# Adding the gathered rows on VectorE instead of by an identity product in the edge stage of a graph network

**Profile.** How to read it: one execution, slowest core, us unless ns; L and a number is a source line. 1 busy time by engine, 2 the same in 40 slices (tenths; PEclk the granted TensorE clock), 3 DMA queues, 4 the chain that set the end, 5 groups by cost and what they waited for, 6 DMA issues and landing times. The chain is left out here.

```text
span 4151.5 us, 82516 instructions
## 1 busy us (share of the span) xinstructions
PE 3412.7 (82%) x24382; PEld 2362.3 (57%) x24383; DVE 1681.2 (40%) x4670; ACT 1377.7 (33%) x4208; POOL 852.0 (21%) x927
## 2 busy tenths in 40 slices
PE   5888889999989988978999999996776666656566
PEld 2345556777744444436999999883444444334344
DVE  6766667777602100024421111233444434334344
ACT  5556667788702200024322211232111111111112
POOL 2000000000010000000000000125666656555553
PEclk8999999999999999988999999997667767777778
DMA  2011212333594789842432222332222222222222
GB/s 60 1 45 61 76 62 92 107 102 113 148 237 99 170 191 230 201 123 60 124 97 80 76 77 69 104 91 58 66 64 64 64 58 62 58 59 60 60 55 54
DMA packets 120056, 381.79 MB, mean 92 GB/s; under 512 B 33166, under 2 KB 74620, under 8 KB 106026
## 3 DMA queue, kind: packets, MB, share of 16 engines
q1 hardware_dynamic: 90958, 324.81, 29.0%
q0 software_dynamic: 25664, 51.90, 5.7%
q10 hardware_dynamic: 3154, 1.60, 0.2%
HBM read 294.59 MB, written 83.62 MB: 91 GB/s over the span
## 5 line engine op out<-in xcount | busy, mean ns | idle before, releaser
L2267 POOL DMA_INDIRECT edge_rows<-src_table,src_idx x784 | 757.7, 966 | 524.3 <-issue 192.7
L684 ACT ACTIVATE build_scaled<-build_lanes,w 128x128 f32<-128x128 bf16 x1132 | 428.5, 405 | 306.4 <-DVE build_lanes L639 273.4
L755 PE MATMUL build_ps<-build_keys,build_scaled 128*128 128x300 bf16 (+1 forms) x2264 | 490.8, 299 | 20.5 <-ACT build_scaled L684 17.8
L639 DVE TENSOR_SCALAR build_lanes<-key_id,lane,one_w 128x128 f32<-128x128 f16 x1132 | 388.2, 343 | 236.1 <-PE build_ps L755 180.0
L2383 PEld LDWEIGHTS edge_ps<-edge_hot,edge_act 128*128 128x128 bf16 x2640 | 209.6, 119 | 445.6 <-DVE edge_hot L2301 264.2
L2383 PE MATMUL edge_ps<-edge_hot,edge_act 128*128 128x125 bf16 x2640 | 244.4, 259 | 249.8 <-DVE edge_hot L2301 149.6
L1107 PE MATMUL prop_ps<-prop_rows,y 125*128 125x500 f32 (+1 forms) x1050 | 408.4, 547 | 43.4 <-DMA prop_rows<-adj_rows 36.6
L747 PE MATMUL build_ps<-build_keys,build_lanes 128*128 128x300 bf16 (+1 forms) x1132 | 344.7, 304 | 87.2 <-DVE build_keys L641 72.7
L641 DVE TENSOR_SCALAR build_keys<-key_id,key,win_base 128x300 bf16<-128x300 f16 (+1 forms) x1132 | 404.7, 357 | 0.5 <-issue 0.2
L2365 PE MATMUL edge_ps<-m_store,edge_hot_t 125*128 x2640 | 267.9, 256 | 163.1 <-issue 130.0
L2413 ACT ACTIVATE edge_act<-edge_left 128x512 bf16<-128x512 f32 x196 | 123.4, 630 | 778.9 <-issue 514.3
(11 more groups left out here) (370 smaller groups left out, 5305.0 us busy)
## 6 DMA issues: line engine op xcount, KB each, us to landing
prop_rows<-adj_rows SPq DMA_DIRECT2D x85, 1367.2 KB
cnt_panels<-build_cnt SPq DMA_DIRECT2D x50, 683.6 KB
adj_rows<-build_adj_t SPq DMA_DIRECT2D x25, 1367.2 KB
n<-cnt_panels SPq DMA_DIRECT2D x40, 683.6 KB
orders_panel<-cnt_panels SPq DMA_DIRECT2D x40, 683.6 KB
edge_dst_row<-dst_rows SPq DMA_DIRECT2D x196, 125.0 KB
h<-cnt_panels SPq DMA_DIRECT2D x20, 683.6 KB
prop_rows<-adj_rows SPq DMA_DIRECT2D x85, 158.7 KB
```

The lines of the kernel that those rows point to most:

```text
L639: v.tensor_scalar(lanes[s][:], g.key_id[:, 0:128], g.lane[:, at], g.one_w3[:, at], ALU.is_equal, ALU.mult).then_inc(s_lanes[s], 1)
L684: a.activation(scaled[s][:], half(lanes[s], 1), ACT.Copy, scale=g.w12[:, bass.ds(t, 1)]).then_inc(s_scaled[s], 1)
L755: last = pe.matmul(ps[:, weight_bank(j), 0:KW[j % 2]], half(scaled[s], i), keys[s][:, 0:KW[j % 2]], start=False, stop=False, skip_group_ch ...
L2267: pool.indirect_dma_start(rows[s][:, i, :], None, dr.table, bass.IndirectOffsetOnAxis(ap=g.src_idx[:, t:t + 1], axis=0)).then_inc(s_rows[s ...
```

**Old kernel.**

- time, median of 3 runs (lowest to highest): 4162.89 us (4159.86 to 4188.67)
- the profiled execution: time, span: 4153.3 us, 4151.5 us
- mean granted clock of TensorE in it: 0.897 of full speed
- busy: TensorE, VectorE, ScalarE, GpSimd: 82%, 40%, 33%, 21%
- indirect gathers (line 2267), start of first and of last: 784, at 2832.7 us and at 4111.4 us

**Computes.**

```python
src, dst = (edge_index[0], edge_index[1])
m_in = jnp.concatenate([h[src], h[dst], edge_attr], axis=1)
msg = jax.nn.relu(m_in @ msg_w1 + msg_b1) @ msg_w2 + msg_b2
agg = jax.ops.segment_sum(msg, dst, num_segments=h.shape[0])
```

**Change tried.** VectorE adds the gathered rows to TensorE's partial sums and writes the result to a buffer in SBUF (`pre`). The identity product is gone; the last product of the edge values now closes the accumulation and raises a new semaphore `s_part`. ScalarE and VectorE make the three parts from `pre`, which VectorE overwrites in place, instead of from PSUM. VectorE raises `s_pre`, so its addition frees the gathered rows. VectorE's order within a slot changes too: the first remainder now comes ahead of the one-hot matrix of a later slot, the second one behind it, and the addition for the slot after next comes last.

```diff
--- before.py
+++ after.py
@@ -2214,7 +2214,7 @@
     with Phase(nc, "edge") as ph:
         rows = [ph.sb(f"rows{s}", [128, GT, D]) for s in range(SLOTS)]
         act = [ph.sb(f"act{s}", [128, 3, W], BF16) for s in range(SLOTS)]
-        left = [ph.sb(f"left{i}", [128, W]) for i in range(2)]
+        pre = [ph.sb(f"pre{i}", [128, W]) for i in range(2)]
         hot = ph.sb("hot", [128, GT * B], BF16)
         hot_t = [ph.sb(f"hot_t{s}", [B, W], BF16) for s in range(SLOTS)]
         dst_row = [ph.sb(f"dst_row{s}", [B, W], I16) for s in range(SLOTS)]
@@ -2228,6 +2228,7 @@
         s_ea = [ph.sem(f"ea{s}") for s in range(SLOTS)]
         s_hot_t = [ph.sem(f"hot_t{s}") for s in range(SLOTS)]
         s_free = [ph.sem(f"free{s}") for s in range(SLOTS)]
+        s_part = [ph.sem(f"part{s}") for s in range(SLOTS)]
         s_pre = [ph.sem(f"pre{s}") for s in range(SLOTS)]
         s_high = [ph.sem(f"high{s}") for s in range(SLOTS)]
         s_left = [ph.sem(f"left{s}") for s in range(SLOTS)]
@@ -2307,32 +2308,47 @@
 
                 blocks.each(s, False, one)
 
-            def parted(r, s):
+            def with_rows(r, s):
+
+                v.wait_ge(s_part[s], r + 1)
+                v.wait_ge(s_rows[s], r * (16 * GT) + 16 * GT)
+                v.tensor_tensor(pre[s % 2][:], ps[:, s, :], rows[s][:].rearrange("p a k -> p (a k)"),
+                                ALU.add).then_inc(s_pre[s], 1)
+
+            def left(r, s):
 
                 v.wait_ge(s_high[s], r + 1)
-                v.scalar_tensor_tensor(left[s % 2][:], ps[:, s, :], 0.0, act[s][:, 0, :], ALU.max,
+                v.scalar_tensor_tensor(pre[s % 2][:], pre[s % 2][:], 0.0, act[s][:, 0, :], ALU.max,
                                        ALU.subtract).then_inc(s_left[s], 1)
+
+            def low(r, s):
+
                 v.wait_ge(s_mid[s], r + 1)
-                v.tensor_tensor(act[s][:, 2, :], left[s % 2][:], act[s][:, 1, :], ALU.subtract).then_inc(s_low[s], 1)
+                v.tensor_tensor(act[s][:, 2, :], pre[s % 2][:], act[s][:, 1, :], ALU.subtract).then_inc(s_low[s], 1)
 
             def round_of(r, last):
+                def ahead(s, n, op, *more):
+                    if s + n < SLOTS:
+                        op(r, s + n, *(False for _ in more))
+                    elif not last:
+                        op(r + 1, s + n - SLOTS, *(True for _ in more))
+
                 for s in range(SLOTS):
                     sums(r, s)
-                    if s + 3 < SLOTS:
-                        turned(r, s + 3, False)
-                    elif not last:
-                        turned(r + 1, s + 3 - SLOTS, True)
-                    if s + 1 < SLOTS:
-                        parted(r, s + 1)
-                    elif not last:
-                        parted(r + 1, 0)
+                    ahead(s, 1, left)
+                    ahead(s, 3, turned, True)
+                    ahead(s, 1, low)
+                    ahead(s, 2, with_rows)
 
             v.memset(ps[:, SUMS, 0:B], 0.0)
-            v.memset(a3.agg_t[:], 0.0)
-            v.wait_ge(s_lane, 2)
+            v.memset(a3.agg_t[:], 0.0).then_inc(s_lane, 1)
+            v.wait_ge(s_lane, 3)
             for s in range(3):
                 turned(0, s, False)
-            parted(0, 0)
+            with_rows(0, 0)
+            left(0, 0)
+            low(0, 0)
+            with_rows(0, 1)
             with v.Fori(0, ROUNDS - 1) as r:
                 round_of(r, False)
                 blocks.advance(r)
@@ -2348,15 +2364,16 @@
             for s in range(SLOTS):
                 pe.sem_inc(s_free[s], 1)
                 pe.sem_inc(s_pre[s], 1)
-                pe.sem_inc(s_left[s], 1)
+
+            def edge_values(s, i, **at):
+                return pe.matmul(ps[:, s, i * 128:(i + 1) * 128], ea_row[s][:, i * 128:(i + 1) * 128], a3.w_parts[:],
+                                 skip_group_check=True, **at)
 
             def inputs(r, s, ahead):
 
-                pe.wait_ge(s_left[s], r + 1)
+                pe.wait_ge(s_pre[s], r + 1)
                 pe.wait_ge(s_ea[s], r * 16 + 16)
-                for i in range(GT):
-                    pe.matmul(ps[:, s, i * 128:(i + 1) * 128], ea_row[s][:, i * 128:(i + 1) * 128], a3.w_parts[:],
-                              start=i == 0, stop=False, skip_group_check=True)
+                edge_values(s, 0, start=True, stop=False)
 
                 def one(d):
                     pe.wait_ge(s_hot_t[s], used[s].next())
@@ -2368,9 +2385,9 @@
                     last.then_inc(s_free[s], 1)
 
                 blocks.each(s, ahead, one)
-                pe.wait_ge(s_rows[s], r * (16 * GT) + 16 * GT)
-                pe.matmul(ps[:, s, :], g.ident[:], rows[s][:].rearrange("p a k -> p (a k)"), start=False, stop=True,
-                          skip_group_check=True).then_inc(s_pre[s], 1)
+                for i in range(1, GT - 1):
+                    edge_values(s, i, start=False, stop=False)
+                edge_values(s, GT - 1, start=False, stop=True).then_inc(s_part[s], 1)
 
             def sums(r, s):
                 pe.wait_ge(s_low[s], r + 1)
@@ -2408,9 +2425,9 @@
             with a.Fori(0, ROUNDS) as r:
                 for s in range(SLOTS):
                     a.wait_ge(s_pre[s], a.snap(r + 2))
-                    a.activation(act[s][:, 0, :], ps[:, s, :], ACT.Relu).then_inc(s_high[s], 1)
-                    a.wait_ge(s_left[s], a.snap(r + 2))
-                    a.activation(act[s][:, 1, :], left[s % 2][:], ACT.Copy).then_inc(s_mid[s], 1)
+                    a.activation(act[s][:, 0, :], pre[s % 2][:], ACT.Relu).then_inc(s_high[s], 1)
+                    a.wait_ge(s_left[s], a.snap(r + 1))
+                    a.activation(act[s][:, 1, :], pre[s % 2][:], ACT.Copy).then_inc(s_mid[s], 1)
 
 
 def update_phase(nc, g, a3, out):
```

**Forecast.** TensorE's turn was taken to set the edge stage's 6.1 us slot; without the identity product GpSimd's 5.0 us gathers bound it, 1.1 us less per slot, 220 us over 196 slots, some 130 counted: 4030 us, range 3930 to 4170.

**After the run.** The kernel now needs 0.75% more time.

The changed kernel took 4199.24 us (median of 10 runs, 4193.3 to 4210.56), the kernel before 4165.43 us beside it (median of 10 runs, 4154.98 to 4188.67). The ratio is 1.0075, with a 95% interval of 1.0055 to 1.0094: 0.75% slower. The profiled execution of the changed kernel has a span of 4199.5 us and a mean granted clock of 0.821, where before had 0.897.

The account below looks back on a forecast made before the run.

Parts of the forecast that it names:

- TensorE's turn: Edge stage: edge values, node products, identity product and sums on TensorE, taken as the loop setting the 6.1 us slot.
- the product's 1.68 us: Edge stage, TensorE: identity product's two passes of 842 ns per slot, taken out, leaving 4.4 us of 6.1.
- The floor of the gathers: Edge stage, GpSimd: four gathers fill 5.0 us and become the floor, 1.1 us less per slot, 220 us over 196.
- VectorE's addition: Edge stage: priced like the same-shape subtraction, 0.69 us, bringing VectorE from 2.5 to 3.2 us per slot, under the gathers.
- the wait for the gather moves into VectorE's order: Edge stage: wait lands ahead of the next one-hot; one reason to count some 130 us of the 220.
- The clock: Edge stage: TensorE may be granted less clock with less to do; one reason to count some 130 us of 220.
- The rival: VectorE's 2.9 us idling hangs on gathers; addition adds 0.69 us per slot, 135 us, near 4298 us; slower by over 1%: 0.17.
- The outcome within 1%: Whole kernel: the time stays within 1% of the kernel before; chance 0.18.

**Why the prediction was wrong.**

**The main cause.** The forecast was 4030 us, between 3930 and 4170; the changed kernel took 4199.24 us, 0.75% more than the kernel before. The slot of the edge stage is paced by GpSimd's gathers, not by TensorE's work. With one gather per slot instead of four the kernel before took 3706.16 us in place of 4140.82; even slots took 3.2 us in place of 6.1, and slots on average 4.2 us in place of 6.5, with all of TensorE's work left in. So taking the identity product from TensorE could gain little: taken out alone, with nothing in its place, it gave a ratio of 0.9896, 42 us. The change then lost more than that, since VectorE, in a new order, frees the rows instead of TensorE. With the product out, a full extra addition on VectorE that nothing waits for left the ratio at 0.9881, while the changed kernel with its addition cut to one column, but its order and signals kept, stood at 1.0054. The step between the two, 1.7% or 69 us (4183.49 less 4114.48), is 0.35 us per slot, and in the profiled executions GpSimd waited 64.3 us longer.

**The step that failed.** The prediction took TensorE's turn as the loop that sets the slot, since VectorE and ScalarE were idle for over half of the time, and so subtracted the product's 1.68 us from the slot's 6.1 us. That subtraction is the wrong one: the 6.1 us were four gathers of 1.25 us and 1.1 us of wait for a signal that came only behind them, at granted clocks of 0.50, 0.72 and 1.00 alike. With the product out the median slot went from 6.13 to 6.07 us only. In a trace this could have been read from the sums' recorded end, 4.26 us ahead of the one instruction that waits for them alone. Over all slots the product's removal was worth 0.22 us per slot and not 1.1 us. The term itself was also priced a little high: the product's passes overlap, and 296.0 us for 196 products are 1.51 us each.

**The floor of the gathers.** It was seen rightly that four gathers fill 5.0 us and that this would be the floor. What was wrong is that the 1.1 us above it are TensorE's work to give: GpSimd's idle time ahead of the gathers fell from 524.3 to 444.0 us with the product out, by 15%, and stood at 529.3 us after the change. There GpSimd went on without a wait (under 0.5 us) to 109 of 195 slots, against 40 before, but waits of over 3 us took it back: 232.8 us instead of 149.8.

**VectorE's addition.** Its price was right, 686 ns against 693 forecast, and so was the view that VectorE had room for it: the extra addition that nothing waits for cost 134.0 us of VectorE and no time. What was passed over is the place of the signal. The prediction named that the wait for the gather moves into VectorE's order, and counted it only among the reasons for a smaller gain. VectorE now waits for TensorE at one place more in each slot, and frees the rows only when it comes past it: it idles 384.1 us ahead of the addition to the aggregate and 146.9 us ahead of the rows addition.

**The clock.** That TensorE might be granted less was foreseen; from 2900 to 3000 us it fell from 0.72 to 0.50. It is not the cause of the loss: with the product out alone the clock was at 0.50 as well and the kernel faster than before, and with one gather per slot the changed kernel ran at 0.50 within 11 us of the kernel before at 0.95. The Trainium skill says that the throttle is the default and activity releases it (TensorE: Matmul & The Clock Gate, section What's actually happening). The trace agrees in direction: with less work per slot the clock stayed at the lower of its two levels. How much busy time is recorded does not tell the level by itself: with one gather per slot the changed kernel had TensorE busy for 94.53 of 100 us at 0.50.

**The rival.** The strongest way to the other side was that VectorE's 2.9 us of idling per slot hang on the gathers, and its condition was right: with one gather per slot that idle time fell from 455.1 to 100.5 us in all. Its price was not: it put the addition's own 0.69 us on every slot, 135 us in all, where the loss is 34 us, and with the addition made in PSUM, cutting it to one column took the ratio only from 1.0089 to 1.0054. The outcome within 1% had been given a chance of 0.18.

**What stays open.** Why TensorE's signals come late while gathers run is not shown. It is not a wait for the rows themselves: of 196 identity products before the change, two waited for a gather, for 6.1 us in all, as this line of the gathers' view has it (us, times):

```profile
  PEld edge_ps L2372: 6.1, 2
```

Whether GpSimd's issuing or the traffic of the gathers delays the signals was not tried, nor was VectorE's new order apart from its freeing the rows.

**What to carry to other kernels.**

An engine whose recorded work fills 70% of a stretch need not set its pace: look whether what follows starts when the work is recorded as done, and if it starts microseconds later, take away the other suspect (here three of four gathers) before taking work from the engine. When a cheap operation moves to an idle engine, price the signal with it: if a buffer's release or the start of the next transfer now waits for that engine's turn, the operation's own length is the smaller part. A wait that moves into an engine's program also holds up everything that stands behind it there.

**What the runs showed of the hardware.**

- TensorE's signals came microseconds late, and in bunches, while four indirect gathers per slot were issued: in 163 of 215 cases the next signal of its sums came over 1 us after their recorded end. With one gather per slot in the changed kernel all 214 came within 0.05 us. VectorE's idle time ahead of the addition that waits for the sums was 455.1 us with four gathers per slot and 100.5 us with one, in the kernel before.
- A gather instruction of GpSimd took 943 to 961 ns on average, in each of the eight kernels run here, where no VectorE instruction ran beside it. It got longer beside some of VectorE's instructions: 1188 ns in the changed kernel beside the one-hot matrix made from 16-bit integers (others of VectorE's instructions often ran beside the same gathers), 963 ns beside the rows addition. VectorE's load alone does not tell it: the extra addition that nothing waits for added 134.0 us to VectorE and left the mean of all gathers at 977 ns, against 988 without it. The Trainium skill has a lock that could do this (SBUF — State Buffer, section Who interferes with whom): VectorE and GpSimd share a pair of ports, and one blocks the other. That the addition in PSUM left the mean at 1009 ns, against 1013, shows that the first remainder's reading of two operands from SBUF is not the main cause; no run here isolated another.
- With the identity product in, the clock went to and fro between its two levels: three slots that follow each other had 1.00, 0.72 and 0.50. With the product taken out alone, it was at the lower one from 2900 to 3000 us, where TensorE was busy for 59.41 of 100 us. With one gather per slot the changed kernel had TensorE busy for 94.53 of 100 us and the clock still at 0.50, while the kernel before had 84.46 of 100 us and 0.95.
